# The second layer's bias: a TensorE product of three bf16 parts, or a VectorE addition into the row's x2

**Trace summary.** One profiled execution on the slowest core, in us unless ns is written; L12 is line 12 of the kernel. 1 busy time (PEld: TensorE's weight loads), 2 busy tenths in 40 slices (PEclk: granted clock), 3 DMA queues, 4 the chain that ended last, 5 costly groups with the idle time before them and its releaser, 6 DMA issues.

```text
span 194.6 us, 6539 instructions
## 1 busy us (share of the span) xinstructions
PE 170.8 (88%) x2308; PEld 130.3 (67%) x2308; DVE 132.2 (68%) x535; ACT 102.8 (53%) x327; POOL 91.0 (47%) x157
## 2 busy tenths in 40 slices
PE   0569699999999999999999996669899999999980
PEld 0455356666666766667666674459799989999960
DVE  6542649899999999999988998875232444544420
ACT  2150326766577766686676553250555666555640
POOL 4361402466443677655864436561034454444552
PEclk9999999999999999999999999657999999999996
DMA  3218085899122221224600000012222122120000
GB/s 100 69 33 227 0 279 154 242 260 282 49 62 71 83 47 56 83 71 126 188 21 17 3 16 31 16 44 67 62 57 60 55 58 65 51 57 15 17 12 0
DMA packets 16072, 15.59 MB, mean 80 GB/s; under 512 B 2958, under 2 KB 13459, under 8 KB 16040
## 3 DMA queue, kind: packets, MB, share of 16 engines
q1 hardware_dynamic: 11608, 8.14, 16.0%
q10 hardware_dynamic: 3184, 4.90, 7.9%
q0 software_dynamic: 1248, 2.14, 3.4%
HBM read 8.32 MB, written 7.30 MB: 80 GB/s over the span
## 4 chain that ended last, share of the span: by engine, by line
PE 77%; DVE 5%; issue 4%; POOL 3%; ACT 1%; POOLq 1%; DVEq 0%
PE ps_S L924 12%; PE ps_PT L1081 10%; PE ps_O L981 8%; PE ps_PT L933 7%; PE ps_T L1060 7%; PE ps_QKV L1060 6%; PE ps_M L966 4%; PE ps_PT L870 4%; PE ps_S L913 3%; PE ps_T L996 2%; PE ps_QKV L884 2%; PE ps_T L1032 2%; PE ps_QKV L885 2%; PE ps_QKV L887 2%; PE ps_PT L1083 2%
## 5 line engine op out<-in xcount | busy, mean ns | idle before, releaser
L469 POOL DMA_INDIRECT out_dram<-res,idx x23 | 23.9, 1037 | 35.3 <-DVE idx L823 31.5
L492 ACT COPY probsT<-ps_PT 128x512 f32<-128x512 f32 x32 | 18.6, 586 | 25.5 <-PE ps_PT L933 25.5
L460 POOL DMA_INDIRECT token_rows<-x_all,slot x16 | 16.7, 1046 | 25.8 <-DVE x_all L764 23.6
L721 DVE TENSOR_REDUCE row_max<-ps_S 128x8 f32<-128x512 f32 x32 | 20.6, 685 | 7.9 <-PE ps_S L924 7.9
L842 DVE SCALAR_TENSOR_TENSOR res<-ps_PT,tok 128x128 f32<-128x128 f32 x23 | 8.1, 351 | 24.9 <-PE ps_PT L1083 24.9
L1081 PE MATMUL ps_PT<-w_sb,hidT 128*128 (+1 forms) x184 | 24.4, 276 | 0.0
L924 PE MATMUL ps_S<-k_st,qT 32*64 32x256 f32 x256 | 23.0, 432 | 1.4
L1081 PEld LDWEIGHTS ps_PT<-w_sb,hidT 128*128 128x128 f32 x184 | 22.4, 192 | 0.1
L933 PE MATMUL ps_PT<-ident,probs 128*128 128x128 f32 x128 | 21.0, 290 | 0.0
L407 POOL TENSOR_TENSOR k_st<-kT,own_head 128x512 f32<-128x512 f32 x16 | 16.7, 1045 | 8.8 <-ACT qT L507 8.6
L727 DVE TENSOR_TENSOR under_max<-ps_S,row_max 128x512 f32<-128x512 f32 x32 | 20.4, 680 | 0.0
(11 more groups left out here) (172 smaller groups left out, 378.9 us busy)
## 6 DMA issues: line engine op xcount, KB each, us to landing
token_rows<-zeros ACTq DMA_DIRECT2D x3, 1092.5 KB, 6.2
w_sb<-in_w_b_dram SPq DMA_DIRECT2D x8, 258.0 KB
w_sb<-in_w_dram SPq DMA_DIRECT2D x8, 256.0 KB
tok<-token_rows SPq DMA_DIRECT2D x23, 66.5 KB, 1.9
token_rows<-zeros ACTq DMA_DIRECT2D x1, 1311.0 KB, 6.8
cT<-in_ctx_T_dram SPq DMA_DIRECT2D x16, 64.0 KB, 2.1
x_all<-in_x_dram SPq DMA_DIRECT2D x1, 768.0 KB, 5.3
out_dram<-res,idx POOLq DMA_INDIRECT x23, 2.2
```

The lines of the kernel that those rows point to most:

```text
L469: nc.gpsimd.indirect_dma_start(out_rows, bass.IndirectOffsetOnAxis(ap=idx[:, j.n:j.n + 1], axis=0), res[j.of(4)][:], None, bounds_check=TO ...
L492: nc.scalar.copy(probsT[:, cols], ps_PT[:, cols]).then_inc(PT_read, 1)
L721: nc.vector.reduce_max(row_max[:, half * HP:half * HP + HP], ps_S[:, half * 512:half * 512 + 512].rearrange("p (h k) -> p h k", k=S), AX_X ...
```

**Starting point.**

- median time: 196.55 us
- profiled execution, its own time: 196.3 us
- its span in the profile: 194.6 us
- TensorE (PE) busy: 170.8 us, 88%
- VectorE (DVE) busy: 132.2 us, 68%
- ScalarE (ACT) busy: 102.8 us, 53%
- GpSimd (POOL) busy: 91.0 us, 47%
- chain that ended last, by engine: PE 77%, DVE 5%, issue 4%, POOL 3%
- PE busy in 150 to 180 us: 30.0 of 30.0 us
- DVE busy in 150 to 180 us: 14.3 of 30.0 us

**Task.**

```python
def ffn(hidden, w_red, wg, w1, b1, w2, b2):          # 2048 tokens, D = 128, F = 512, E = 8 experts
    logits = (x @ w_red) @ wg_n.T
    gates = softmax(logits); idx = argmax(gates); scores = gates[idx]
    h = gelu(einsum('td,edf->etf', x, w1) + b1)
    y = einsum('etf,efd->etd', h, w2) + b2            # the bias of the change
    return y[idx] * scores

x = x + tanh(g_xattn) * attention(layernorm(x), ctx, ctx, mask, ...)
x = x + tanh(g_ffn)   * ffn(layernorm(x), ...)        # x before this line is called x2
```

**Change tried.** The bias is loaded once onto all 128 partitions (128 copies of 4 KB, in the place of one 4 KB load), ahead of the large load of x on the same queue. The cut into three parts, the way through DRAM and the product with three rows are gone. VectorE has one new operation per expert tile, which replaces the x2 of tile j+1 in its buffer by b2 * scale + x2.

```diff
-                sp.dma_start(b2_spread[:], b2.rearrange("e (a c) -> (e a) c", c=E * D // P)).then_inc(ld_bias, 16)
+                sp.dma_start(b2_all[:], b2.rearrange("(o e) d -> o (e d)", o=1).to_broadcast([P, E * D])).then_inc(ld_bias, 16)
                 sp.dma_start(x_all[:, 4:NT, :], xt[:, 4:NT, :]).then_inc(ld_x[2], 16)
...
-                if step.base == 2:
-
-                    sp.wait_ge(b2_cut_ready, 1)
-                    sp.dma_start(b2_dram.rearrange("k (p c) -> p k c", p=P), b2_cut[:]).then_inc(bias_out, 16)
-                if step.base == 3:
-                    sp.wait_ge(bias_out, 16)
-                    sp.dma_start(b2_parts[:], b2_dram).then_inc(bias_in, 16)
...
-                dve.wait_ge(ld_bias, 16)
-                then(nc.vector.tensor_copy(b2_cut[:, 0], b2_spread[:]))
-                then(nc.vector.tensor_tensor(b2_rest[:, 0], b2_spread[:], b2_cut[:, 0], ALU.subtract))
-                then(nc.vector.tensor_copy(b2_cut[:, 1], b2_rest[:, 0]))
-                then(nc.vector.tensor_tensor(b2_rest[:, 1], b2_rest[:, 0], b2_cut[:, 1], ALU.subtract))
-                nc.vector.tensor_copy(b2_cut[:, 2], b2_rest[:, 1]).then_inc(b2_cut_ready, 1)
...
                 j = step.tile(1)
+                e = j.n if j else 0
                 if j and j.n >= E:
...
                     e = dve.value_load(plan[0:1, 0, j.n - E:j.n - E + 1], min_val=0, max_val=E - 1)
                     nc.vector.tensor_copy(w1_now[j.of(2)][:], w1_sb[:, bass.ds(e, 1), :].rearrange("p o f -> p (o f)")).then_inc(w1_ready, 1)
+                if j:
+                    rows = tok[j.of(RING)]
+                    dve.wait_ge(tok_normal, j.n + 1)
+                    nc.vector.scalar_tensor_tensor(out=rows[:, 0:D], in0=b2_all[:, bass.ds(e * D, D)], scalar=rows[:, SCALE:SCALE + 1],
+                                                   in1=rows[:, 0:D], op0=ALU.mult, op1=ALU.add).then_inc(res_base, 1)
 
                 j = step.tile(-1)
                 if j:
 
                     dve.wait_ge(res_done, j.n + 1)
+                    dve.wait_ge(res_base, j.n + 1)
...
-            pe.wait_ge(bias_in, 16)
...
-                        nc.tensor.matmul(ps_Y[j.of(2)], hidT[j.of(2)][:, c * P:c * P + P],
-                                         w2_sb[:, bass.ds(e, 1), c, :].rearrange("p o d -> p (o d)"), start=(c == 0), stop=False)
-                    nc.tensor.matmul(ps_Y[j.of(2)], ones_bf[0:3, :], b2_parts[:, bass.ds(e * D, D)],
-                                     start=False, stop=True).then_inc(res_done, 1)
+                        ins = nc.tensor.matmul(ps_Y[j.of(2)], hidT[j.of(2)][:, c * P:c * P + P],
+                                               w2_sb[:, bass.ds(e, 1), c, :].rearrange("p o d -> p (o d)"),
+                                               start=c == 0, stop=c == FC - 1)
+                    ins.then_inc(res_done, 1)
```

More of the change, by code:

```diff
@@ L104, in flamingo_block @@
     rows_dram = nc.dram_tensor("token_rows", (ROWS, ROW), F32, kind="Internal").ap()
-    b2_dram = nc.dram_tensor("b2_parts", (3, E * D), BF16, kind="Internal").ap()
     with ExitStack() as stack:
@@ L159, in flamingo_block @@
         w2_sb = sb("w2_sb", [P, E, FC, D])
[L160 to L163, removed]
+        b2_all = sb("b2_all", [P, E * D])
         x_all = sb("x_all", [P, NT, D])
@@ L235, in flamingo_block @@
         ld_c = [sem(f"ld_c{i}") for i in range(2)]
-        bias_out, bias_in = sem("bias_out"), sem("bias_in")
         pool_step, consts, v_clear, ident_ready, ones_ready = sem("pool_step"), sem("consts"), sem("v_clear"), sem("ident_ready"), sem("ones_ready")
@@ L241, in flamingo_block @@
         bv_ready, attn_bias_done, attn_bias_ready = sem("bv_ready"), sem("attn_bias_done"), sem("attn_bias_ready")
-        wq_ready, wo_ready, mask_ready, b2_cut_ready = sem("wq_ready"), sem("wo_ready"), sem("mask_ready"), sem("b2_cut_ready")
+        wq_ready, wo_ready, mask_ready = sem("wq_ready"), sem("wo_ready"), sem("mask_ready")
         stats1_done, mv1_done, veps1_done, rstd1_done, xn_done = (sem(n) for n in ("stats1_done", "mv1_done", "veps1_done", "rstd1_done", "xn_done"))
@@ L260, in flamingo_block @@
         loaded = [sem(f"loaded{i}") for i in range(RING)]
-        tok_normal = sem("tok_normal")
+        tok_normal, res_base = sem("tok_normal"), sem("res_base")
         tokT_done, tokT_read, w1_ready, hid_done, hid_ready, res_done, res_ready = (
@@ L845, in _ @@
             dve.wait_ge(ld_experts, LD_EXPERTS)
+            dve.wait_ge(ld_bias, 16)
             expert_steps.run(experts)
```

**Estimate beforehand.** TensorE was taken to set the expert stage's pace; 196.55 us minus 3.7 us for the bias product plus 0.1 us gave 193.0 us, range 192.3 to 194.3 us.

**After the run.** The edit saved 3.1% of the run time.

The kernel after the change took 190.41 us (median of 4 runs, 189.73 to 190.76), against 196.51 us before (median of 4). The ratio is 0.9687, with a 95% interval of 0.966 to 0.9714: it is 6.1 us or 3.1% faster. The forecast was 193.0 us with a range of 192.3 to 194.3 us. The direction held; the gain was 1.7 times the forecast one of 3.55 us.

What follows compares the result with a forecast made beforehand.

Steps and rivals of the forecast that it cites:

- The step that failed: Expert stage: taking the bias product off TensorE's chain 23 times saves 22 x 0.16 + 0.17 = 3.7 us.
- the hedge: Expert stage: the 3.7 us saving would be a little less if the product hid part of its neighbours' switch.
- VectorE stays behind TensorE: Expert stage: with the new operation VectorE needs about 1.9 to 2.0 us of a 2.09 us step, still ahead of TensorE.
- register address: Expert stage: addressing for VectorE's new operation adds an estimated 0.1 to 0.2 us to its 0.35 us.
- The load in front of x: Kernel start: 512 KB ahead delays x about 3.5 us against 3.4 us VectorE idle; costs nothing or a few tenths.
- The five small VectorE operations early on: Early attention: VectorE loses five small operations beside a full TensorE, worth about nothing.
- The rival: Late x holds start by 3 us, VectorE's planned step about 2.4 us; near 200 us. Slower by over 0.5%: chance 0.03.

**Why the gain was 6.1 us and not 3.6 us.**

**The main cause.** TensorE sets the pace of the expert stage, and a matmul that contracts over only three rows, between matmuls that contract over 128, cost it 0.35 us per tile: 0.16 us in its own place and 0.2 us in the first layer behind it, whose eight matmuls took 1.09 us and take 0.89 us without it. With the product alone left out, and VectorE as before, the step of the first eight tiles went from 2.25 to 1.89 us and the kernel took 190.4 us, the time of the whole change (190.41 us). With the product made over 128 rows, the added ones zero, the step was 2.0 us and the kernel took 191.98 us. So of the 0.35 us, 0.11 us is the price of one more matmul and 0.24 us comes from its being short. What the traces show of these 0.24 us: at the change from full to short rows and at the change back, the weight load that is otherwise pulled ahead of the running matmul (0.10 us ahead in the trace of after) starts only together with its own matmul. With two short products in a row the second cost just 0.06 us.

The Trainium skill, TensorEngine Tiling (Array Packing), Key Properties, says: "Changing tiling mode (not just tile) drains the TensorE". The costs here fit that: two changes per tile, 0.24 us more than the 128-row product (0.35 - 0.11 us), and no such cost where a short bf16 product follows a short one. That the three-row product counts as another mode than its neighbours is an inference, and the drain itself is in no row; the rows show only the late weight loads.

**The step that failed.** The forecast took 0.16 us per tile for the product, the time under the product's own line in the chain of waits, 22 times, and 0.17 us once, "a little less if the product hid part of its neighbours' switch". This term was mis-sized, and the hedge pointed in the wrong direction: the product cost 0.35 us per tile. A chain of waits gives a line the time from the end modelled for the matmul before it to its own end; what an instruction does to the next one stands under the next one. The sign was in the rows that the forecast used: eight matmuls of the first layer at 1.09 us and eight of the second layer, of the same form, at 0.89 us. The 0.2 us between them was the second half of the product's price. A small slip lies in the count too: the product at 187.42 us is that of the tile before the last, so 22 products stood on the chain and not 23; the last tile's own, at 188.60 us, lay beside GpSimd's last transfers.

The sum that the traces give is 21 steps x 0.35 us + 0.17 us = 7.5 us off TensorE's chain, 1.4 us of it given back in the planned tiles (next paragraph), and 0.3 us for a later start of the stage: 5.9 us between the two spans.

**VectorE stays behind TensorE: right on the addition, wrong on the margin.** The forecast gave VectorE about 1.9 to 2.0 us of work in a planned step, against a TensorE step of 2.09 us. TensorE's step alone became 1.90 us, so VectorE was no longer clearly ahead, and a planned step came out at 1.96 us. The new operation is not what holds it: the kernel without product and without the new operation had the same 1.96 us. In that kernel the copy of the next tile's weights ended 0.06 us before the first layer that reads it, where it had been 0.7 us before, and in every second planned tile the eight matmuls took 1.02 us or more in place of 0.89 us. In one of these tiles the copy itself came later, and the step was some 0.2 us longer on top. Together this took back 1.4 us in the trace of after and 1.3 us in that of the kernel without the product. With the 128-row product, at a step of 2.0 us, the load came about 0.2 us after the copy in most planned tiles, was late in one only, and the other steps were as long as those of the first eight tiles, which have no copy. That the copy is the cause fits all of this but is not shown, since no run moved it. The new operation stands behind the copy in VectorE's list, as the forecast said, and with the product kept it moved nothing either (ratio 1.001, 0.9979 to 1.0041). The 0.1 to 0.2 us that the forecast estimated for its register address is in no row: in the trace of after it starts at 159.56 us, when the copy (159.18 + 0.46 us) is just ending, and takes 0.34 us.

**The load in front of x: harmless, as said, but its size and its slack were off.** It was expected to push the large load of x by about 3.5 us, against 3.4 us of idle time in VectorE. The load took 2.1 us longer to land (7.4 for 5.3 us). It landed at about 20.8 us, 2.4 us before VectorE reads the first tile of it (23.24 us, and 23.22 us before), so the idle time before the scores, still 3.42 us, was not even touched.

**The five small VectorE operations early on: right.** They were said to be worth about nothing. Before, they ran between 31.54 and 32.51 us; one and the same store into the sorted table, late in the attention, started at 123.73 us before and at 123.62 us after. TensorE was busy for 68.75 us of the stretch from 30 to 100 us before and 68.73 us after.

**The rival** was a late x that holds the start by 3 us, with a VectorE step of 2.4 us, ending near 200 us. Neither half came: x was there 2.4 us before its use, and the planned step was 1.96 us.

**What to carry to other kernels.**

A matmul with a contraction of a few rows between full ones is to be priced from the step with and without it, not from its own line; here it cost 0.35 us for 0.16 us shown. Where such a product has to stay, two ways are measured here: filling its operands with zeros to 128 rows took the price to 0.11 us, and two short bf16 products in a row paid for the change only once. When TensorE's step shrinks, look for the next wait in the planned order of the other engines: here the weight copy, which had 0.7 us to spare, ended 0.06 us before its reader, and would be the next thing to try.

**What the runs showed of the hardware.**

- Among full 128-row fp32 matmuls, a 128-row bf16 one costs 0.11 us; a three-row one 0.35 us; two three-row ones 2.31 - 1.90 = 0.41 us; a one-row fp32 one, in two passes, 2.51 - 1.90 = 0.61 us. The last was the dearest; whether for its single row or for its two passes is open.
- Late weight loads go with a longer group even with no short product near: in the kernel without the product, the eight matmuls whose first load started together with its matmul (both at 160.22 us) took 1.02 us, their neighbours 0.89 to 0.90 us.
- The bf16 weight load of the three-row operand took 0.09 us and that of the 128-row operand 0.10 us, both with 128 columns. The Trainium skill, TensorE: Matmul & The Clock Gate, LDWEIGHTS (loading the stationary operand), says that the columns count and not the contraction rows; by that rule, the trace agrees for the load's own length, and the 0.24 us between the two products do not come from a longer load.
- The granted clock of TensorE was 1.00, that is 2.4 GHz, from 150 to 180 us both before and after. TensorE's clock has no part in the difference of the steps.
- VectorE's copy of the weights became a little longer in the faster stage (0.43 to 0.47 us in one step of each), and VectorE's idle time before the copy, for which the profile shows no wait, rose from 0.35 to 0.53 us. Why was not tried.
